# Five low words of the first group's made weight tiles move from VectorE to GpSimd, between its DMA issues

## The edit

The low words of tiles 3 to 7 are computed by GpSimd with the same subtraction over 128x1024 elements. Tiles 0 to 2 stay with VectorE. GpSimd's instructions run in the order written: low word 3 stands ahead of `load_b`, 4 in the middle of it, 5 ahead of `load_rest`, 6 in the middle of it and 7 behind it. The other groups issue the same loads in the same order as before.

```diff
-            def load_rest(index):
-                for b, i in enumerate(index):
+            def load_rest(index, start=0):
+                for b, i in enumerate(index, start):
...
-            def load_b(index, part):
-                for b, i in enumerate(index):
+            def load_b(index, part, start=0):
+                for b, i in enumerate(index, start):
...
+            def made_low(u):
+
+                s = (SPLIT_W + u) % SPLIT_SLOTS
+                wait(plain_lo, u)
+                wait(plain_hi, u + 1)
+                pool.tensor_tensor(split[:, s, 1, :], base_t[:, u], split[:, s, 0, :].bitcast(F32), ALU.subtract)\
+                    .then_inc(plain_lo, 1)
...
                 load_a(index, A_up, 1)
-                load_b(index, 0)
-                load_rest(index)
                 if g == 0:
+                    made_low(3)
+                load_b(index[0:4], 0)
+                if g == 0:
+                    made_low(4)
+                load_b(index[4:], 0, 4)
+                if g == 0:
+                    made_low(5)
+                load_rest(index[0:4])
+                if g == 0:
+                    made_low(6)
+                load_rest(index[4:], 4)
+                if g == 0:
+                    made_low(7)
                     wait(w_added, KC)
                     pool.memset(rest_in[:].bitcast(F32), 0.0).then_inc(ranks_zeroed, 1)
...
                     beside_turn(0, u)
-                    if u < 5:
-                        made_unit(3 + u)
                     dve.wait_ge(base_turned, min(KC, 5 + u))
                     x1_low(0, u)
```

## What the kernel has to compute

```python
def reference(x, itok_B_0_15, itok_B_2_6, ...):      # x: (32, 64, 1024)
    # layer 0: a 64x64 mixing matrix for each sequence, chosen by an index, then an adapted linear layer
    mixed = einsum('bct,bcd->bdt', x, L0_cond_weights[itok_B_0_15])
    base = einsum('bsd,od->bso', mixed, W_base) + b_base
    decoded = (einsum('bsr,eor->ebso', mixed @ enc0.T, coefs0 * mask0)
               + einsum('bsr,eor->ebso', mixed @ enc1.T, coefs1 * mask1))
    x = x + base + 0.5 * real_fourier_orthogonal_multiply(decoded).sum(axis=0)

    # layer 1: gated feed-forward, 1024 -> 2752 -> 1024, rank-16 adapters chosen by an index
    def lora_add(base, inp, A, B):
        t = einsum('bri,bni->bnr', A[0][itok_B_2_6], inp)
        return base + einsum('bor,bnr->bno', B[0][itok_B_2_6], t) * 0.5
    act = silu(lora_add(x @ W_gate.T, x, A_gate, B_gate)) * lora_add(x @ W_up.T, x, A_up, B_up)
    down = lora_add(act @ W_down.T, act, A_down, B_down)
    return x + einsum('bsi,oi->bso', down, sign(L1_ffn_weight)) + bias
```

## Baseline

| what | before |
|---|---|
| median of three runs | 1933.46 us (1933.19 to 1934.63) |
| profiled execution, its own time | 1932.06 us |
| profiled execution, span of the trace | 1930.4 us |
| PE (TensorE matmul) busy | 1906.6 us, 99% of the span |
| DVE (VectorE) busy | 1471.7 us, 76% |
| ACT (ScalarE) busy | 764.9 us, 40% |
| POOL (GpSimd) busy | 542.1 us, 28% |
| chain that ended last, by engine | PE 91%, DVE 4%, ACT 2%, issue 2% |

### One profiled run, no edit

One profiled execution on the slowest core, in us unless ns is written; L12 is line 12 of the kernel. 1 busy time (PEld: TensorE's weight loads), 2 busy tenths in 40 slices (PEclk: granted clock), 3 DMA queues, 4 the chain that ended last, 5 costly groups with the idle time before them and its releaser, 6 DMA issues.

```text
span 1930.4 us, 31401 instructions
## 1 busy us (share of the span) xinstructions
PE 1906.6 (99%) x9080; PEld 1602.4 (83%) x9080; DVE 1471.7 (76%) x2459; ACT 764.9 (40%) x1441; POOL 542.1 (28%) x935
## 2 busy tenths in 40 slices
PE   7999999999999999999999999999999999999998
PEld 6878888888988888888898888888889888888887
DVE  6887777777678777787777877777877787777786
ACT  4444333334344333343444433333335443334331
POOL 4641222213315212221513322212071322222100
PEclk9999999999999999999999999999999999999999
DMA  9765444543466544443447655454234655555411
GB/s 238 173 131 114 101 100 97 120 94 95 126 143 133 109 107 108 101 101 76 130 111 141 125 111 121 103 111 105 73 107 125 130 122 115 117 110 117 97 43 44
DMA packets 320629, 218.38 MB, mean 113 GB/s; under 512 B 177192, under 2 KB 311208, under 8 KB 320544
## 3 DMA queue, kind: packets, MB, share of 16 engines
q1 hardware_dynamic: 281952, 188.43, 43.1%
q0 software_dynamic: 36352, 24.19, 6.6%
q10 hardware_dynamic: 2240, 4.72, 0.7%
HBM read 204.35 MB, written 12.58 MB: 112 GB/s over the span
## 4 chain that ended last, share of the span: by engine, by line
PE 91%; DVE 4%; ACT 2%; issue 2%; DMA 0%; SPq 0%; DVEq 0%; ACTq 0%
PE ps L1490 26%; PE ps L1492 25%; PE ps L1491 25%; PE ps L1701 6%; PE ps L1628 2%; PE ps L1548 2%; PE ps L1549 2%; DVE ps L934 2%; PE ps L1513 1%; PE ps L1567 1%; DVE split L920 1%; PE ps L1514 1%; ACT split L631 0%; DMA fourier_table<-fourier 0%; ACT hidden L631 0%
## 5 line engine op out<-in xcount | busy, mean ns | idle before, releaser
L1490 PE MATMUL ps<-x,split 128*128 128x512 f32 x1376 | 538.7, 392 | 4.1 <-DVE split L920 3.7
L1492 PE MATMUL ps<-x,split 128*128 128x512 f32 x1376 | 537.0, 390 | 0.0
L1491 PE MATMUL ps<-x,split 128*128 128x512 f32 x1376 | 536.1, 390 | 0.0
L631 ACT ACTIVATE split<-ps 128x512 fp32r<-128x512 f32 x344 | 203.0, 599 | 451.1 <-DVE ps L934 441.9
L530 POOL DMA_DIRECT2D nat_ad<-L_cond_A_down x224 | 136.9, 618 | 731.9 <-DVE ps L934 722.7
L1492 PEld LDWEIGHTS ps<-x,split 128*128 128x128 f32 x1376 | 258.4, 188 | 55.6
L1491 PEld LDWEIGHTS ps<-x,split 128*128 128x128 f32 x1376 | 258.7, 188 | 54.5
L1490 PEld LDWEIGHTS ps<-x,split 128*128 128x128 f32 x1376 | 259.1, 188 | 53.6 <-DVE split L920 5.5
L1490 PE MATMUL ps<-hidden 128*128 128x512 f32 x672 | 261.8, 390 | 0.0
L1491 PE MATMUL ps<-hidden 128*128 128x512 f32 x672 | 261.8, 390 | 0.0
L1492 PE MATMUL ps<-hidden 128*128 128x512 f32 x672 | 261.8, 390 | 0.0
(11 more groups left out here) (141 smaller groups left out, 2743.6 us busy)
## 6 DMA issues: line engine op xcount, KB each, us to landing
nat<-L_cond_W_gate SPq DMA_DIRECT2D x336, 128.0 KB
nat<-L_cond_W_up SPq DMA_DIRECT2D x336, 128.0 KB
nat_down<-L_cond_W_down SPq DMA_DIRECT2D x112, 384.0 KB, 6.4
nat_a<-L_ffn_weight SPq DMA_DIRECT2D x128, 128.0 KB, 2.7
nat<-effective_weight SPq DMA_DIRECT2D x24, 512.0 KB
nat<-x SPq DMA_DIRECT2D x16, 512.0 KB
nat_b<-L_cond_B_gate POOLq DMA_DIRECT2D x224, 24.0 KB, 2.2
nat_b<-L_cond_B_up POOLq DMA_DIRECT2D x224, 24.0 KB, 2.1
```

Source lines behind the costliest of these rows:

```text
L631: act.activation(dst, src, func).then_inc(piece_hi, 1)
L1490: pe.matmul(dst, a[0], b[0], start=first, stop=False)
L1491: pe.matmul(dst, a[0], b[1], start=False, stop=False)
L1492: return pe.matmul(dst, a[1], b[0], start=False, stop=last)
```

## Timing with the edit

Slower: a run takes 1.0% more time than it did.

| what | before | after |
|---|---|---|
| median | 1933.97 us | 1953.74 us |
| ratio | | 1.0104, 95% interval 1.0092 to 1.0116 |
| profiled execution, its own time | 1932.06 us | 1953.26 us |
| profiled execution, span | 1930.4 us | 1951.6 us |
| DVE busy | 1471.7 us | 1466.6 us |

(The median of before is that of all runs beside which the changed kernel was timed.) One of the six executions after the change took 3231.45 us at a mean granted clock of 0.558 and is left out of the ratio; the other five took 1952.76 to 1954.10 us, with a median of 1953.70. The kernel is 19.8 us slower, 1.0%. VectorE was relieved by 5.1 us and GpSimd took on 13.6 us; neither number is near 19.8.

What follows compares the result with a forecast made beforehand. TensorE was taken to bound the kernel; GpSimd's issues and subtractions start tile 7 16.6 us later, VectorE's relief buys nothing: 1933.5 + 16 = 1949.5 us, 8 times in 10 between 1943.5 and 1955.5.

Steps and rivals of the forecast that it cites:

- what is taken off VectorE buys nothing: Low words of tiles 3 to 7: the 6.2 us taken off VectorE lie off the path, as TensorE bounds.
- the serial chain on GpSimd: GpSimd's queue from high word 3: issues of 9.55 and 21.2 us plus five subtractions start tile 7 16.6 us later.
- the price of a subtraction: Each moved subtraction on GpSimd: estimated 2.4 us, twice VectorE's 1.23 us, with 1.6 to 3.3 us allowed.
- the strongest alternative: GpSimd's issues don't hold up its next instruction: low word 7 ends at 74.2 us, kernel 1933 us; within 0.2%: 0.03.
- tile 7's product was priced at full speed: TensorE behind low word 7: later work starts from tile 7's product, nothing absorbs the delay, so 16 us reach the end.

## Review

### Why the prediction was right in its chain and short in its size

**Main cause.** The kernel became 19.8 us slower (1933.97 to 1953.74 us) because GpSimd works through its queue in order, and the low words of tiles 6 and 7 stood behind the DMA issues of the remaining rows, 16 ahead of low word 6 and another 16 ahead of low word 7, of 0.54 to 0.63 us each. High word 7 was ready at 76.1 us, GpSimd came to the low word at 90.87 us, and TensorE, which the rest of the kernel hangs on, idled 5.5 us before tile 6 and 6.0 us before tile 7. With the same five subtractions on GpSimd but fewer issues ahead of them, the kernel took 1935.45 us; with only the low words of tiles 6 and 7 given back to VectorE it took 1936.78 us. The kernel before took 1933.46 us beside these.

**Right: what is taken off VectorE buys nothing.** The prediction said that the 6.2 us of VectorE's subtractions lay off the path, as VectorE was ahead of need. VectorE's busy time fell by 5.1 us, and in the stretch of these tiles TensorE had no wait for VectorE before the change that this could have shortened.

**Right: the serial chain on GpSimd.** The prediction let GpSimd work off issues and subtractions one after the other. The chain was summed as the end of high word 3, 30.8 us of issues and five subtractions of an estimated 2.4 us each, with tile 7 to start 16.6 us later. In the trace the issues between the words took 30.0 us and the subtractions 12.4 us in place of 12.0. Tile 7 started at 93.27 instead of 74.5 us, 18.8 us later; 2.3 us of that were there already at the second making of weight tiles, ahead of the first moved low word, which leaves 16.5 us, and the prediction had rounded its 16.6 down to 16. Tile 6 was to be 8 us late; it was 10.2 (79.15 against 68.99 us), again with those 2.3 us inside.

**Right: the price of a subtraction.** Twice VectorE's 1.23 us was the guess for one on GpSimd, 2.35 to 2.80 us came. The Trainium skill (GPSIMD Engine Reference, section Elementwise — side-by-side cycle accounting) has the two-input add at 1.96 times VectorE's time; the undisturbed ones here, 2.35 to 2.41 us, are 1.9 to 2.0 times, so the trace agrees.

**Refuted: the strongest alternative.** It was that issues are handed off and don't hold up GpSimd's next instruction, and the time would then have stayed at 1933 us. Each subtraction in the trace starts only when the last issue ahead of it ends (64.60 us behind issues from 60.25 us on, with no gap).

**Missed: tile 7's product was priced at full speed.** The step that failed is the one that took 16 us of delay straight to the end, "The work behind tile 7 (ranks, gate and up) starts from its product", as though the product itself would still take 5.45 us. It took 7.73 us: after the wait of 6.0 us the granted clock was 0.50 of full, 1.2 instead of 2.4 GHz, until about 98 us. That is a term of 2.3 us that the sum didn't have. With TensorE's waits filled by matmuls whose sums nobody uses, the clock stayed at 1.00, the product took 5.57 us, and the time from the second making of weight tiles to the ranks behind tile 7 was 2.4 us shorter than after the change; the kernel took 1950.07 us, 16.6 us more than the kernel before. Tile 6's product was slow as well, and it cost nothing, since tile 7 waited for GpSimd in any case. The Trainium skill (TensorE: Matmul & The Clock Gate, section HAM oscillation — how this bites in real kernels) tells of the same loss, a matmul kernel whose work starts cold after each wait for data; the trace here agrees.

**Missed: about 1 us more.** 16.5 and 2.3 us make 18.8 of 19.8. The profiled executions differ by more than the medians, by 21.2 us (1932.06 and 1953.26 us), as in the one after the change 2.3 us were lost before the changed instructions, on the way to the second making of weight tiles. In the other kernels tried, alike up to that point or nearly so, this start was 0.3, 0.6, 1.8 and 2.0 us later than before. What moves it was not tried; it stays open.

**A rival that was partly true elsewhere.** Contention between GpSimd and VectorE was a possible cause. After the change the only signs of it are two subtractions of 2.72 and 2.80 us on GpSimd beside 2.35 to 2.41, and one of VectorE of 0.78 beside 0.67 us: some 0.7 us on GpSimd's chain. Where GpSimd did equal work with unused results and VectorE kept all of its own, VectorE's subtraction was stretched three times from 0.69 to 2.38 us, and the kernel took 1937.59 us. As the loads behind those subtractions were issued late there too, this also bounds what late loads cost.

### What to carry to other kernels

Before work is moved to an engine that looks idle, write down its queue in order and place the new work in it: what counts is how many us of instructions stand between the moment its input is ready and its turn, not its own 2.4 us. On GpSimd each DMA issue was such an instruction here, 0.54 to 0.63 us; loads that nobody needs soon belong behind work that TensorE waits for. Then look at when those loads are needed: with 20 issues moved behind the low words, VectorE waited 1.06 us for one of them.

When a delay opens a wait of several us on TensorE, add the work after it at the lower clock, as long as that work is on the path; here 2.3 us on top of 16.5.

### What the runs showed of the hardware that was not expected

Beside a subtraction of GpSimd, some subtractions of VectorE ended as late as if they had waited for the whole of it. VectorE's subtraction of two SBUF tiles took 3.49 instead of 0.69 us when GpSimd's began 0.5 us after it (67.37 and 67.89 us; GpSimd's own took its usual 2.41), in the kernel with the five subtractions on GpSimd and fewer issues ahead of them. It took 2.38 us when GpSimd's was under way (49.78 against 48.96 us), in the kernel where GpSimd's results were unused. The Trainium skill (SBUF — State Buffer, section SBUF: two separate sides) says that of a VectorE instruction with two SBUF inputs and a GpSimd one that reads SBUF the one that starts first gets the shared ports for the whole instruction, and the other waits. The second case agrees. The first differs: there VectorE's was recorded as started when GpSimd's came, and yet it ended 0.56 us after GpSimd's. So the recorded starts do not tell who gets through; what does was not tried. After the change itself it went the other way, with VectorE's started at 50.58 us and done in 0.69, and GpSimd's, from 50.81 us, stretched to 2.72.

The low clock also came behind a shorter wait. In the kernel with fewer issues ahead of the low words TensorE waited 2.41 us for the adapter of the remaining rows, and the matmuls from 102.09 us on lasted 0.63 us for some 3 us, the mean granted clock from 101.5 to 104.5 us being 0.54. Where GpSimd did equal work with unused results, TensorE waited 1.90 us there and 1.05 us soon behind it, and the granted clock was 0.50 from 104 to 109 us. In the kernel before, TensorE waited 1.04 and 1.11 us at the same points, and the granted clock stayed at 1.00.
